# A full-height query tile for the scores of the second attention

### What does this kernel compute?

```python
def _L1_attn_ref(x, Wq, bq, Wk, bk, Wv, bv, Wo, bo):
    H, HD = 32, 16
    b, l, d = x.shape                     # 1, 1024, 512 here
    q = (x @ Wq.T + bq).reshape(b, l, H, HD).transpose(0, 2, 1, 3)
    k = (x @ Wk.T + bk).reshape(b, l, H, HD).transpose(0, 2, 1, 3)
    v = (x @ Wv.T + bv).reshape(b, l, H, HD).transpose(0, 2, 1, 3)
    scores = jnp.einsum('bhqd,bhkd->bhqk', q, k) / math.sqrt(HD)
    scores = jnp.where(jnp.tril(jnp.ones((l, l), bool)), scores, -jnp.inf)
    att = jax.nn.softmax(scores, axis=-1)
    out = jnp.einsum('bhqk,bhkd->bhqd', att, v)
    return out.transpose(0, 2, 1, 3).reshape(b, l, d) @ Wo.T + bo

x = x + _L1_attn_ref(_layernorm(x, axis=-1), ...)
```

### What was edited?

The tile `q` gets a slot for every head, with all 128 partitions: the 64 of the head itself hold its queries, the other 64 stay zero from one memset on GpSimd at the start of ATT1. ScalarE writes the queries with two instructions of 64 partitions in place of one of 128. The score products contract 128 partitions: both heads of the pair in `k`, of which the zeros take out the neighbour. To make room, a tile of zeros becomes narrow and is read by broadcast, and three tiles of the output move to memory that the layer norm used.

```diff
-            m.q = a("q", [P, m.heads // 2, HALF], F32R)
+            m.q = a("q", [P, m.heads, HALF], F32R)
             m.k = a("k", [P, m.heads // 2, T], F32R)
-            m.zero = a("zero", [P, TT, HD1])
-            m.out = a("out", [P, HALF])
-            m.o_hi = a("o_hi", [P, 1, HALF], F32R)
-            m.o_lo = a("o_lo", [P, 1, HALF], F32R)
+            m.zero = a("zero", [P, HD1])
+            m.out = nc.alloc_sbuf_tensor_at("a1_out", [P, HALF], F32, offset=XN_AT + 8 * HALF)
+            m.o_hi = nc.alloc_sbuf_tensor_at("a1_o_hi", [P, 1, HALF], F32R, offset=XN_AT)
+            m.o_lo = nc.alloc_sbuf_tensor_at("a1_o_lo", [P, 1, HALF], F32R, offset=XN_AT + 4 * HALF)
...
-                    nc.gpsimd.memset(m.zero[:, :, :], 0.0).then_inc(sem("pool_pad"), 1)
-                    pool.wait_ge(sem("pool_pad"), 5)
+                    nc.gpsimd.memset(m.zero[:, :], 0.0).then_inc(sem("pool_pad"), 1)
+                    nc.gpsimd.memset(m.q[:, :, :].bitcast(F32), 0.0).then_inc(sem("pool_pad"), 1)
+                    pool.wait_ge(sem("pool_pad"), 6)
...
-                            nc.gpsimd.tensor_tensor(v[:, :, old:old + HD1], m.zero[:, :, :], m.zero[:, :, :], ALU.add)
+                            zero = m.zero[:, :].rearrange("p (one d) -> p one d", one=1).broadcast_to((P, TT, HD1))
+                            nc.gpsimd.tensor_tensor(v[:, :, old:old + HD1], zero, zero, ALU.add)
...
                         act.wait_ge(ph.sem("qk_turned"), ph.tiles + (t + 1))
-                        nc.scalar.activation(m.q[:, :, t * P:(t + 1) * P], Y[:, 0, :].rearrange("p (h q) -> p h q", q=P), ACT.Copy,
-                                             scale=HD1 ** -0.5).then_inc(ph.sem("q_out"), 1)
+                        pairs = m.q[:, :, t * P:(t + 1) * P].rearrange("p (h two) q -> p h two q", two=2)
+                        for i in range(2):
+                            r = slice(64 * i, 64 * i + 64)
+                            ins = nc.scalar.activation(pairs[r, :, i, :], Y[r, 0, :].rearrange("p (h q) -> p h q", q=P), ACT.Copy,
+                                                       scale=HD1 ** -0.5)
+                        ins.then_inc(ph.sem("q_out"), 1)
...
                 if c.kind == ATT3:
                     split(c.cb + 1)
+                else:
+                    act.wait_ge(sem("pool_pad"), 6)
...
                             if c.kind == ATT1:
-                                r = slice(64 * (u % 2), 64 * (u % 2) + 64)
-                                nc.tensor.matmul(out_, m.q[r, u // 2, q * P:(q + 1) * P], m.k[r, u // 2, lo:hi], start=True, stop=not diag)
+                                nc.tensor.matmul(out_, m.q[:, u, q * P:(q + 1) * P], m.k[:, u // 2, lo:hi], start=True, stop=not diag)
```

### Where does the old version spend its time?

One profiled execution on the slowest core, in us unless ns is written; L12 is line 12 of the kernel. 1 busy time (PEld: TensorE's weight loads), 2 busy tenths in 40 slices (PEclk: granted clock), 3 DMA queues, 4 the chain that ended last, 5 costly groups with the idle time before them and its releaser, 6 DMA issues. The chain is left out here.

```text
span 3516.9 us, 44922 instructions
## 1 busy us (share of the span) xinstructions
PE 3066.8 (87%) x15312; PEld 2484.3 (71%) x15312; DVE 1968.2 (56%) x3459; ACT 1434.8 (41%) x2968; POOL 949.9 (27%) x750
## 2 busy tenths in 40 slices
PE   7999999997989999998666667989888898989877
PEld 6787778776766767677455456777777777777765
DVE  3544334456666667576445536656556566656562
ACT  3333333333555656463223223434344444434341
POOL 4454445443111111113022032313222322313222
PEclk9999999998998989889778688999999999999998
DMA  3222222221000000002111121000000001000001
GB/s 114 84 98 90 90 90 94 85 93 48 10 11 1 20 1 10 1 1 75 49 45 36 40 69 51 19 19 19 19 19 19 23 15 37 15 23 19 19 25 51
DMA packets 30149, 144.91 MB, mean 41 GB/s; under 512 B 4176, under 2 KB 4560, under 8 KB 29920
## 3 DMA queue, kind: packets, MB, share of 16 engines
q1 hardware_dynamic: 29920, 141.95, 12.1%
HBM read 139.85 MB, written 2.10 MB: 40 GB/s over the span
## 5 line engine op out<-in xcount | busy, mean ns | idle before, releaser
L547 POOL TENSOR_TENSOR w_lo<-raw,w_hi 128x1024 fp32r<-128x1024 f32 (+1 forms) x292 | 579.1, 1995 | 794.8 <-ACT w_hi L693 623.2
L1363 DVE TENSOR_TENSOR a_pt_lo<-Y,a_pt_hi 128x512 fp32r<-128x512 f32 (+3 forms) x768 | 422.9, 555 | 175.2 <-ACT a_pt_hi L895 168.9
L895 ACT ACTIVATE a_pt_hi<-Y 128x512 fp32r<-128x512 f32 (+3 forms) x768 | 373.9, 491 | 323.3 <-PE Y L1854 315.2
L1344 DVE TENSOR_REDUCE a_nmax<-W 128x1 f32<-128x128 f32 (+7 forms) x512 | 383.3, 753 | 112.2 <-PE W L1835 108.4
L887 ACT ACTIVATE a_prob<-W,a_nmax 128x128 f32<-128x128 f32 (+7 forms) x512 | 378.6, 739 | 116.5 <-DVE a_nmax L1344 112.3
L1854 PE MATMUL Y<-ident,a_prob 128*128 128x128 f32 x2304 | 404.0, 287 | 7.8 <-DVE a_prob L1355 7.3
L693 ACT ACTIVATE w_hi<-raw 128x1024 fp32r<-128x1024 f32 (+1 forms) x260 | 214.8, 843 | 323.5 <-PE Y L350 125.8
L348 PE MATMUL W<-w_hi,xt_hi 128*128 128x512 f32 (+1 forms) x704 | 258.6, 367 | 62.0 <-issue 43.7
L1854 PEld LDWEIGHTS Y<-ident,a_prob 128*128 128x128 f32 x2304 | 276.5, 146 | 40.4 <-DVE a_prob L1355 8.4
L637 POOL TENSOR_TENSOR a_rot<-a_rot,a_by_sin 128x640 f32<-128x640 f32 x64 | 100.1, 1564 | 713.7 <-DVE a_by_sin L1325 713.7
L348 PE MATMUL W<-xt_hi,w_hi 128*128 128x512 f32 (+1 forms) x672 | 267.5, 398 | 18.4 <-issue 7.5
(11 more groups left out here) (291 smaller groups left out, 7103.5 us busy)
## 6 DMA issues: line engine op xcount, KB each, us to landing
raw<-in_weights SPq DMA_DIRECT2D x170, 768.0 KB, 4.2
x<-in_x SPq DMA_DIRECT2D x2, 1024.0 KB, 7.2
out<-x SPq DMA_DIRECT2D x1, 2048.0 KB, 7.4
f_bias<-in_ffn_b SPq DMA_DIRECT2D x6, 256.0 KB
a_bias_qkv<-in_att_qkv_b SPq DMA_DIRECT2D x1, 768.0 KB
f_own_block<-in_own_block SPq DMA_DIRECT2D x2, 256.0 KB
a_bias_o<-in_att_o_b SPq DMA_DIRECT2D x1, 256.0 KB
a_cos<-in_rope_cos SPq DMA_DIRECT2D x1, 256.0 KB
```

What stands on the lines that cost most here:

```text
L547: nc.gpsimd.tensor_tensor(w_lo[to][:, lo:hi], raw[:, slot, lo:hi], w_hi[to][:, lo:hi].bitcast(F32), ALU.subtract).then_inc(sem(f"w_lo_{par ...
L895: nc.scalar.activation(m.pt_hi[s][:, ph.cols(j):HALF], Y[:, s, ph.cols(j):HALF], ACT.Copy).then_inc(ph.sem("pt_hi"), 1)
L1344: nc.vector.tensor_reduce(m.nmax[:, row % 8:row % 8 + 1], ph.scored(row, q), AX, ALU.max, negate=True).then_inc(ph.sem("nmax"), 1)
L1363: nc.vector.tensor_tensor(m.pt_lo[s][:, q], Y[:, s, q], m.pt_hi[s][:, q].bitcast(F32), ALU.subtract)\
```

### How fast was the old version?

| | |
|---|---|
| median of three runs | 3501.13 us (3500.57 to 3513.01) |
| span of the profiled execution | 3516.9 us |
| TensorE matmuls (PE), busy | 3066.8 us, 87% of the span |
| TensorE weight loads (PEld), busy | 2484.3 us, 71% |
| VectorE (DVE), busy | 1968.2 us, 56% |
| ScalarE (ACT), busy | 1434.8 us, 41% |
| GpSimd (POOL), busy | 949.9 us, 27% |
| mean granted TensorE clock | 0.920 |

### What happened to the run time?

New time over old: 0.9741, so faster.

The changed kernel takes 3415.45 us, median of four runs (3411.03 to 3418.84), beside 3501.12 us before (3500.57 to 3513.01): 86 us less. The ratio, with its 95% interval, is 0.9741 (0.9719 to 0.9763), which is 91 us (83 to 98).

A forecast was written before the change was run, and what follows sets the result against it. The prediction took TensorE to bound the second phases. From 3501 us it took 32 us for the second phases and 10 us for the first, added 9 us for the writes: 3468 us, range 3442 to 3492 us (8 in 10).

The forecast's parts named there:

- The main cause: Around the score products: weight loads don't hide where the contraction goes from 128 rows to 64 and back, losing 0.25 us.
- The term of the second phases: Second phases: with 128 rows everywhere the weight loads hide; 128 such rows in four groups give about 32 us.
- the mask's 0.17 us: Second-phase row with the mask: two paces of 0.24 and the mask's 0.17 would be 0.65 us, where 0.82 are taken.
- The term of the first phases: First phases, 128 rows with one score product each: about 0.15 us each, 19 us in all, counted half, 10 us.
- The added work: Between transposes of one tile and the next: a second ScalarE query write, 18.5 us for 32 tiles, counted half, 9 us.
- the half: Of the 18.5 us of added ScalarE writes, 9 us counted, as VectorE's copy of the keys runs beside it.
- The memset of the query tile: GpSimd's memset should lie beside the layer norm, costing 0 to 4 us.
- The feared way to a slower kernel: Gaps round the score products stay, all 18.5 us of writes and the memset lie on the path: 3523 us.

### Why was the prediction right in direction and wrong in size?

The forecast was 3468 us, 33 us less; measured were 3415.45 us, 86 us less, outside the range of 3442 to 3492 us. In what follows a phase has a ramp, from its first transposes of queries to its first transposes of exponents, and a steady part, from there to its last transposes of exponents.

**The main cause, and it was named rightly.** The score products contracted 64 partitions between products of 128. At the changes of height in the traces, TensorE doesn't load the next weights behind the running product, and each row of scores went there and back. In the trace the idle time of the weight loads of the scores and the mask to which the profile gives no cause fell from 101.7 to 3.6 us. With the height of the score products alone changed (a kernel without the zeros, which adds both heads of a pair into each score) it took 3407.58 us, 100 us less by the ratio; with all else of the change but 64-row scores it took 3518.43 us, 9 us more than before by the ratio. That it is the change of height and not the 64-row product shows in a run of the kernel before in which only the order of a row's products was turned, so that it went there and back twice in the second phases: 3559.86 us, 49 us more by the ratio with the same products, of which the second phases account for about 40 and a lower clock in the first phases for the rest. The Trainium skill says under TensorEngine Tiling (Array Packing), Key Properties, that changing the tiling mode drains the TensorE. The traces agree, with 0.30 us more in a row for the second way there and back (1.14 to 1.44 us).

**The term of the second phases was too small: 32 us, where the steady parts alone gave 44.** It set the gain of a row at 0.25 us, from the entry into the scores and from two paces of 0.24 us and the mask's 0.17 us, for 128 rows. Measured is 0.39 us, from the product before the scores to the transposes behind them (1.14 to 0.75). The step that failed is the mask's 0.17 us, taken as its own pace. It was part of the loss: after the change the transposes follow the mask by 0.06 us. That is 0.11 us a row. The two score products also fell to 0.45 us, for 0.48 assumed. The steady part of an undisturbed second phase, with 26 of its 32 rows, went from 84.6 to 73.7 us, which is 44 us for four.

**The term of the first phases was wrong by more: 10 us, where the steady parts gave 37.** It was 0.15 us a row, and half of that, as TensorE was busy for only 54.82 of 60 us from 880 to 940 us, at a clock of 0.87. That window holds the end of a first phase, the output projection and the ramp of the next phase; the steady part ends at 902.84 us. From 860 to 902 us TensorE was busy for 40.86 of 42.00 us, so nothing had to be halved. And a row lost 0.29 us there, at full clock: a head went from 5.46 us (875.72 to 881.18) to 4.28 us (877.67 to 881.95), 1.18 us for four rows. The steady parts of undisturbed phases make 4 x (43.7 - 34.5) = 37 us. Their 25 rows at 0.29 us would make 29 us; these parts also spend less time at half clock than before, and no run separates the two.

**The ramps gained as well.** The first six or seven rows of scores of each phase are made in the ramp. The prediction counted them among its 128 rows of each kind, at its too small price. With the height alone changed the eight ramps took 123.4 us for 137.1, 14 us less. Part of that goes with the clock: granted were 0.71 to 0.87 in the ramps before and 0.82 to 1.00 with the height alone, and at 0.82 a ramp of a first phase took 15.8 and 16.1 us before and 14.8 us with the height alone. A higher granted clock was in no term of the prediction.

**The added work cost about the 9 us of the forecast, in part by luck.** ScalarE now writes the queries of a tile in two instructions of 0.59 us each, in place of one of 0.58; of the 18.5 us that this adds, the prediction counted half, as VectorE's copy of the keys runs beside it. Between the kernel with the height alone and the changed kernel the ramps differ by 133.9 - 123.4 = 10.5 us and the medians by 8 us. The other way round, the tiles and writes with 64-row scores make the ramps 143.6 - 137.1 = 6.5 us longer, and the time 9 us by the ratio. But only 4.4 us is seen as a wait of the score products for these writes, in four places of the changed kernel and in none before. The clock has a part again: where both were granted 0.97, a ramp of a first phase took 14.5 us in the changed kernel and 14.0 us with the height alone. So the half is not shown to be what lies on the path. The memset of the query tile takes 3.5 us on GpSimd, from 823.6 us on, when the attention's ramp has not begun (841.0 us); a cost of its own was not tried apart from the writes.

**The sum with measured terms:** -44 for the steady parts of the second phases, -37 for those of the first, -14 for the ramps and +10 for the added work make -85 us, beside 86 us less by the medians and 91 by the ratio. The terms come from one profiled execution of each kernel, without its disturbed phases, and are known to a few us only.

**The feared way to a slower kernel** was that the gaps round the score products stay and the added writes lie on the path, 3523 us. The run with all of the change but the height, in which the gaps do stay, is near it at 3518 us; in the changed kernel they went.

### What carries over to other kernels?

Ahead of a change that costs a dense stretch of TensorE, look at the timeline of the weight loads beside the products: a load that starts with its own product, after idle time that only "issue" explains, is a load that doesn't hide, and here each row of scores had two. Make sure from the program that its product's data were ready: the profile can call a wait for another engine "issue" too, as the end of the next section shows. A contraction of 64 rows between products of 128 rows can be cheaper with zeros in the other half: here the load took 0.2 us with either height, and the columns stay the same. When the loss is estimated from a trace, take as the undisturbed pace only products away from the disturbance (the product after it is disturbed too), and ask for the window of one stage, not for one that spans the tail and ramp beside it.

### What did the runs show that was not expected?

The load that stalls is the first one of another height, whatever product it belongs to: with a mask product of 64 rows the mask's load started 0.23 us ahead of its product, and the stall came back at the transposes, whose load stood idle for 0.19 us. The Trainium skill tells of weight loads pulled ahead of running products under TensorE: Matmul & The Clock Gate, Step-by-step: what each phase is for, when the row groups don't conflict or the load goes to the background buffer. In these traces loads are pulled ahead between products of the same height, 64 or 128, and at none of the changes of height that were looked at; why the hardware holds them back is not shown by any run here.

In the changed kernel's first phases TensorE is no longer alone at the limit. A timeline of one place in a head (engines DVE and PEld; the first product with the block that VectorE splits is L348):

```profile
877.35 0.69 DVE L1371 TENSOR_TENSOR a_pt_lo<-Y,a_pt_hi 128x512 fp32r<-128x512 f32 x1 [0.46 <-ACT a_pt_hi L901]
878.16 0.19 PEld L348 LDWEIGHTS Y<-a_pt_hi,a_v_pad_hi 128*128 128x128 f32 x1 [0.33 <-issue]
```

The weights load at 878.16, 0.12 us after VectorE ends at 878.04, and VectorE had waited 0.46 us for ScalarE. The profile calls it "issue", but the program of TensorE waits there for that block. It is 0.33 us of a head's 4.28 us, so a next gain in this phase would have to come from ScalarE and VectorE as well; that was not tried.
